# One PSUM bank per stage of the back part, and four banks that gather aggregation tiles during the pipeline

**Profiler page.** How to read it: one execution, slowest core, us unless ns; L and a number is a source line. 1 busy time by engine, 2 the same in 40 slices (tenths; PEclk the granted TensorE clock), 3 DMA queues, 4 the chain that set the end, 5 groups by cost and what they waited for, 6 DMA issues and landing times.

```text
span 668.0 us, 21657 instructions
## 1 busy us (share of the span) xinstructions
PE 573.3 (86%) x9669; PEld 480.3 (72%) x9669; DVE 552.9 (83%) x698; ACT 498.0 (75%) x376; POOL 104.5 (16%) x179
## 2 busy tenths in 40 slices
PE   0379995395999989989999999899889889999998
PEld 0245563395999989989899999899889734444443
DVE  3699996579999998999998999989997469996322
ACT  3469992999999999999989998997910267886000
POOL 2455650200000000000100400000000145542000
PEclk9989999598999989999989999999999999999999
DMA  7367871110011011211011011011006100000222
GB/s 232 147 220 242 291 277 50 82 66 31 36 66 45 24 67 46 86 66 64 5 66 67 3 65 66 4 66 66 3 2 217 40 0 2 1 2 1 94 79 79
DMA packets 14529, 51.18 MB, mean 77 GB/s; under 512 B 2273, under 2 KB 2529, under 8 KB 10337
## 3 DMA queue, kind: packets, MB, share of 16 engines
q1 hardware_dynamic: 14432, 49.72, 21.0%
HBM read 45.39 MB, written 4.33 MB: 74 GB/s over the span
## 4 chain that ended last, share of the span: by engine, by line
DVE 44%; PE 28%; ACT 10%; issue 10%; DMA 4%; POOL 2%; SPq 1%; DVEq 0%; POOLq 0%; ACTq 0%
DVE region L728 13%; PE bank L939 10%; DVE region L720 8%; PE bank L956 8%; ACT region L497 8%; PE bank L943 5%; DVE sums L737 5%; DMA region<-in_x 3%; PE bank L911 3%; DVE sums L750 2%; DVE region L814 2%; DVE vtmp L764 2%; DVE vparts L846 1%; DVE lnst L816 1%; DVE region L826 1%
## 5 line engine op out<-in xcount | busy, mean ns | idle before, releaser
L939 PE MATMUL bank<-vparts,region 128*128 128x132 f16 x4096 | 374.1, 223 | 42.1 <-DVE sums L737 26.0
L939 PEld LDWEIGHTS bank<-vparts,region 128*128 128x128 fp8e4 x4096 | 369.5, 98 | 45.8 <-issue 45.6
L943 PE MATMUL bank<-vparts,adjT 128*128 128x66 f16 x4096 | 373.4, 194 | 1.3 <-issue 1.3
L943 PEld LDWEIGHTS bank<-vparts,adjT 128*128 128x128 fp8e4 x4096 | 367.4, 99 | 0.4 <-issue 0.4
L497 ACT ACTIVATE region<-s1row,sharps 128x2048 fp8e4<-128x2048 f32 x184 | 349.4, 1989 | 16.1 <-DMA s1row<-s_rows 12.4
L728 DVE TENSOR_TENSOR region<-region,adjT 128x2048 uint32<-128x2048 uint32 x64 | 146.4, 2288 | 12.6 <-ACT region L497 11.5
L720 DVE TENSOR_SCALAR region<-s1row,negs 128x2048 uint8<-128x2048 f32 x72 | 91.4, 1279 | 0.6 <-DMA s1row<-s_rows 0.6
L737 DVE TENSOR_REDUCE sums<-bank 128x132 f32<-128x264 f32 x128 | 49.4, 425 | 19.2 <-PE bank L943 19.2
L956 PE MATMUL bank<-region,adjT 128*128 128x512 f16 x256 | 56.1, 379 | 0.0
L956 PEld LDWEIGHTS bank<-region,adjT 128*128 128x128 fp8e4 x256 | 25.0, 98 | 30.2
L911 PE MATMUL bank<-region,vtmp 128*128 128x512 f16 x192 | 44.8, 383 | 0.0
(11 more groups left out here) (129 smaller groups left out, 555.0 us busy)
## 6 DMA issues: line engine op xcount, KB each, us to landing
region<-in_adj SPq DMA_DIRECT2D x16, 1024.0 KB, 5.9
s1row<-s_rows SPq DMA_DIRECT2D x16, 1024.0 KB, 4.6
region<-in_x SPq DMA_DIRECT2D x16, 256.0 KB, 3.3
region<-in_x SPq DMA_DIRECT2D x4, 1024.0 KB, 9.7
out_x<-s1row SPq DMA_DIRECT2D x16, 256.0 KB, 2.0
region<-in_L_gnn_W_seq SPq DMA_DIRECT2D x1, 1024.0 KB, 8.3
vparts<-in_L_gnn_W_out SPq DMA_DIRECT2D x1, 1024.0 KB, 8.3
vparts<-in_L_gnn_weight SPq DMA_DIRECT2D x1, 1024.0 KB, 5.2
```

The source lines that it names most:

```text
L939: pe.matmul(bank[b][:, q * HC:(q + 1) * HC], masks[:, j % SLOTS, key, tile], vparts[:, j % 2, key, :], start=key == 0 and q == 0, stop=Fal ...
L943: ins = pe.matmul(bank[b][:, q * HC + 2 * C:(q + 1) * HC], adjT8[:, key, tile], vparts[:, j % 2, key, 2 * C:HC], start=False, stop=key == ...
```

**Starting point.**

| quantity | value |
|---|---|
| time, median of 3 runs | 669.71 us (668.64 to 670.41) |
| the profiled execution's own time | 669.74 us |
| its span | 668.0 us |
| TensorE (PE) busy | 573.3 us, 86% |
| VectorE (DVE) busy | 552.9 us, 83% |
| ScalarE (ACT) busy | 498.0 us, 75% |
| GpSimd (POOL) busy | 104.5 us, 16% |
| aggregation products (L956) | 256, from 604.0 us on, 56.1 us busy |

**Task.**

```python
h = relu(layernorm(x))
seq = (h @ W_seq).reshape(2048, 16, 32)
scores = leaky_relu(seq.a1[:, None] + seq.a2[None, :]) + (1 - adj) * -65500
hidden = softmax(scores) @ seq                 # for each of the 16 heads
x = x + elu(hidden @ W_out + b_out)

h = relu(layernorm(x))
xq = round(min(h / act_alpha, 1) * 15)         # 4-bit activations
support = relu((xq @ weight_q) * deltas)       # weight_q: 3-bit weights
supq = round(min(support / act_alpha2, 1) * 15)
x = x + (adj @ supq) * (act_alpha2 / 15)
```

**Modification.** The two banks of each of the four stages become one: bank 0 for the hidden transposes, bank 1 for the W_out product, bank 2 for the activation transposes, bank 3 for the second layer's product. A stage's next tile waits until the bank has been read out. Output tile t of the aggregation gathers in bank (t + 4) % 8, so tiles 0 to 3 use banks 4 to 7; from step 10 on, each step adds what supq allows to these four tiles. The table `EARLY` now holds tiles 4 to 7, in banks 0 to 3 when those stages have ended.

```diff
@@ -249,8 +249,10 @@
 
         C_STEPS = NT + 8
 
-        EARLY = {NT + 1: [(0, 8)], NT + 2: [(1, 9)], NT + 3: [(0, 10), (2, 8)], NT + 4: [(1, 11), (3, 8)],
-                 NT + 5: [(2, 12), (0, 12)], NT + 6: [(3, 13), (1, 13)], NT + 7: [(0, 14), (2, 14)]}
+        OPEN = 4
+
+        EARLY = {NT + 1: [(4, 8)], NT + 2: [(5, 9)], NT + 3: [(4, 10), (5, 10)], NT + 4: [(4, 11), (5, 11)],
+                 NT + 5: [(6, 12)], NT + 6: [(6, 13), (4, 13), (5, 13)], NT + 7: [(7, 14), (4, 14)]}
 
         @block.sync
         def _(sp):
@@ -535,7 +537,7 @@
                     act.wait_ge(hidp_ready, u + 1)
                     if u >= 2:
                         act.wait_ge(zsum_ready, u - 1)
-                    act.activation(hidT[:, u % 2].rearrange("p l c n -> p (l c) n"), bank16[u % 2], ACT.Copy
+                    act.activation(hidT[:, u % 2].rearrange("p l c n -> p (l c) n"), bank16[0], ACT.Copy
                                    ).then_inc(hidT_ready, 1)
                 if t >= 1 and t + 1 < NT:
                     hidden_high(t + 1)
@@ -544,7 +546,7 @@
                     act.wait_ge(supp_ready, u + 1)
                     if u >= 2:
                         act.wait_ge(sup_ready, u - 1)
-                    act.activation(us[:, u % 2, :], bank[6 + u % 2][:], ACT.Relu, scale=pc("sup_scale")).then_inc(us_ready, 1)
+                    act.activation(us[:, u % 2, :], bank[3][:], ACT.Relu, scale=pc("sup_scale")).then_inc(us_ready, 1)
                 u = t - 8
                 if 0 <= u < NT:
                     act.wait_ge(us_up, u + 1)
@@ -823,7 +825,7 @@
                     dve.wait_ge(zsum_ready, u + 1)
                     if u >= 2:
                         dve.wait_ge(e_ready, u - 1)
-                    dve.scalar_tensor_tensor(zs[:, u % 2, :], bank[2 + u % 2][:], pc("z_back"), brow[:], ALU.mult, ALU.add
+                    dve.scalar_tensor_tensor(zs[:, u % 2, :], bank[1][:], pc("z_back"), brow[:], ALU.mult, ALU.add
                                              ).then_inc(z_ready, 1)
                     dve.wait_ge(z_ready, u + 1)
                     dve.wait_ge(x1_loaded, 64)
@@ -839,7 +841,7 @@
                     dve.wait_ge(qTp_ready, u + 1)
                     if u >= 2:
                         dve.wait_ge(supp_ready, u - 1)
-                    dve.tensor_scalar(qT[:, u % 2], bank16[4 + u % 2][:, 0:KC, :], ACT_LEVELS, None, ALU.min).then_inc(qT_ready, 1)
+                    dve.tensor_scalar(qT[:, u % 2], bank16[2][:, 0:KC, :], ACT_LEVELS, None, ALU.min).then_inc(qT_ready, 1)
                 u = t - 7
                 if 0 <= u < NT:
                     dve.wait_ge(us_ready, u + 1)
@@ -848,7 +850,7 @@
                 dve.wait_ge(fin_full, t + 1)
                 if t >= 4:
                     dve.wait_ge(out_done[t % 4], 16 * (t // 4))
-                dve.scalar_tensor_tensor(outs[:, t % 4, :], bank[t % 8][:], fscale[:, t:t + 1], x1[:, t, :],
+                dve.scalar_tensor_tensor(outs[:, t % 4, :], bank[(t + OPEN) % 8][:], fscale[:, t:t + 1], x1[:, t, :],
                                          ALU.mult, ALU.add).then_inc(fin_done, 1)
 
         @block.tensor
@@ -953,7 +955,7 @@
 
                 pe.wait_ge(sup_ready, upto)
                 for jt in range(added[t], upto):
-                    ins = pe.matmul(bank[t % 8][:], adjT8[:, jt, t * P:(t + 1) * P], supq[:, jt, :],
+                    ins = pe.matmul(bank[(t + OPEN) % 8][:], adjT8[:, jt, t * P:(t + 1) * P], supq[:, jt, :],
                                     start=jt == 0, stop=jt == NT - 1)
                 if upto == NT:
                     ins.then_inc(fin_full, 1)
@@ -965,55 +967,60 @@
                 u = t - 5
                 if 0 <= u < NT:
                     pe.wait_ge(qb_ready, u + 1)
-                    if u < 2:
-                        pe.wait_ge(evac_done, H * NB + 5 + u)
+                    if u < 1:
+                        pe.wait_ge(evac_done, H * NB + 3)
                     else:
-                        pe.wait_ge(qT_ready, u - 1)
+                        pe.wait_ge(qT_ready, u)
                     for c in range(KC):
-                        ins = pe.transpose(bank16[4 + u % 2][:, c, :], qb[:, u % 2, c * P:(c + 1) * P], identh[:])
+                        ins = pe.transpose(bank16[2][:, c, :], qb[:, u % 2, c * P:(c + 1) * P], identh[:])
                     ins.then_inc(qTp_ready, 1)
                 u = t
                 if u < NT:
                     pe.wait_ge(hid_low, u + 1)
-                    if u < 2:
-                        pe.wait_ge(evac_done, H * NB + 1 + u)
+                    if u < 1:
+                        pe.wait_ge(evac_done, H * NB + 1)
                     else:
-                        pe.wait_ge(hidT_ready, u - 1)
+                        pe.wait_ge(hidT_ready, u)
                     for part in range(2):
                         for c in range(KC):
-                            ins = pe.transpose(bank16[u % 2][:, part * KC + c, :], hid16[:, u % 2, part, c * P:(c + 1) * P],
+                            ins = pe.transpose(bank16[0][:, part * KC + c, :], hid16[:, u % 2, part, c * P:(c + 1) * P],
                                                identh[:])
                     ins.then_inc(hidp_ready, 1)
                 u = t - 6
                 if 0 <= u < NT:
                     pe.wait_ge(qT_ready, u + 1)
                     pe.wait_ge(wq_ready, 1)
-                    if u < 2:
-                        pe.wait_ge(evac_done, H * NB + 7 + u)
+                    if u < 1:
+                        pe.wait_ge(evac_done, H * NB + 4)
                     else:
-                        pe.wait_ge(us_ready, u - 1)
+                        pe.wait_ge(us_ready, u)
                     for c in range(KC):
-                        ins = pe.matmul(bank[6 + u % 2][:], qT[:, u % 2, c, :], wq[:, c, :], start=c == 0, stop=c == KC - 1)
+                        ins = pe.matmul(bank[3][:], qT[:, u % 2, c, :], wq[:, c, :], start=c == 0, stop=c == KC - 1)
                     ins.then_inc(supp_ready, 1)
                 u = t - 1
                 if 0 <= u < NT:
                     pe.wait_ge(hidT_ready, u + 1)
-                    if u < 2:
-                        pe.wait_ge(evac_done, H * NB + 3 + u)
+                    if u < 1:
+                        pe.wait_ge(evac_done, H * NB + 2)
                     else:
-                        pe.wait_ge(z_ready, u - 1)
+                        pe.wait_ge(z_ready, u)
                     for c in range(KC):
                         for n, (a, b) in enumerate(THREE):
-                            ins = pe.matmul(bank[2 + u % 2][:], hidT[:, u % 2, a, c, :], wout16[:, c, b, :],
+                            ins = pe.matmul(bank[1][:], hidT[:, u % 2, a, c, :], wout16[:, c, b, :],
                                             start=c == 0 and n == 0, stop=c == KC - 1 and n == 2)
                     ins.then_inc(zsum_ready, 1)
 
+                for tile in range(OPEN):
+                    if t >= 10:
+                        if added[tile] == 0:
+                            pe.wait_ge(evac_done, H * NB + OPEN + tile + 1)
+                        aggregate(tile, t - 9)
                 for tile, upto in EARLY.get(t, ()):
-                    if tile < 2 and added[tile] == 0:
-                        pe.wait_ge(hidT_ready, NT)
-                    elif added[tile] == 0:
-                        pe.wait_ge(z_ready, NT)
+                    if added[tile] == 0:
+                        pe.wait_ge((hidT_ready, z_ready, qT_ready, us_ready)[tile - OPEN], NT)
                     aggregate(tile, upto)
+            for tile in range(OPEN, 2 * OPEN):
+                pe.wait_ge((hidT_ready, z_ready, qT_ready, us_ready)[tile - OPEN], NT)
             for t in range(NT):
                 if t >= 8:
                     pe.wait_ge(fin_done, t - 7)
```

**Forecast.** VectorE was taken to bound the pipeline, TensorE alone the end after it drained. Savings of 6.0 - 1.6 - 1.2 = 3.2 us, less some tenths at the seams, left 2.9: 666.8 us, range 664.8 to 669.4.

**Outcome.** The edit cost 2.9% of the run time.

| quantity | before | after |
|---|---|---|
| time, median | 669.98 us (6 runs) | 688.90 us (6 runs) |
| ratio | | 1.0293, 95% interval 1.0262 to 1.0324 |
| the profiled execution's own time and span | 669.74, 668.0 us | 688.19, 686.4 us |
| TensorE busy | 573.3 us | 577.5 us |
| aggregation products | 256 | 256 |

The change made the kernel 19 us slower; 666.8 us was predicted. Lines from the back part on are two higher in the new kernel: L975, L986, L998 and L1009 are the products and transposes that were L973, L984, L996 and L1007, L540 and L549 are ScalarE's L538 and L547.

The account below looks back on a forecast made before the run.

Parts of the forecast that it names:

- VectorE holds the pipeline at 4.76 us a step, TensorE has 4.13 us of work in it: Back part, from about 530 us: VectorE busy 19.59 of 20 us sets the step; TensorE idles about 0.63 us of each.
- The W_out bank makes TensorE wait for VectorE, once and not per step: Output layer's products in the pipeline: waiting for VectorE's eviction puts TensorE about 1.2 us later against VectorE, once.
- The other three banks are read out in time: Pipeline stages besides the output layer's product: their single banks were claimed to be read out in time; no size given.
- Seven steps grow by 0.23 us: Pipeline steps 10 to 16: with four gathered products TensorE needs 4.99 us against VectorE's 4.76, 1.6 us more together.
- 28 products move out of the drain and save 6.0 us: Aggregation behind the pipeline: four products per step, 0.86 us, move into steps 10 to 16, leaving 6.0 us less behind it.
- as many as before: Drain, steps 17 to 21: 38 products between the last stages, an unchanged number, so no new hole expected there.
- The strongest way to a slower kernel, a late ScalarE and a loop over two steps, 670.5 us: Pipeline: late TensorE delays ScalarE's copy, exponential and VectorE's x1; 0.6 us more per step, growth 4.2 instead of 1.6 us.
- A kernel slower by over 0.3%: Whole kernel: the outcome of a time more than 0.3% above the kernel before, given a chance of 0.07.

**Why the prediction was wrong.**

The prediction was 666.8 us and faster; the kernel took 688.9 us, 19 us more than before. The main cause is a loop of waits that the single bank of the second layer's product makes with the program order of ScalarE. It was tested from both sides: with that one bank made single and nothing else changed, the kernel took 692.0 us against 671.3 before; with all single banks and the gathering of the new kernel, but ScalarE's read-out of that bank moved ahead of its copy of the hidden transposes, it took 668.0 us.

- *VectorE holds the pipeline at 4.76 us a step, TensorE has 4.13 us of work in it.* Right for the kernel before. With three of the stages on a single bank and the second layer's left on two, the step stayed at 4.76 us and the kernel at 671.4 us.
- *The W_out bank makes TensorE wait for VectorE, once and not per step.* Right in effect. With three stages on a single bank TensorE waited 0.47 us in each step for the eviction, out of time that it had idle, and the steps of 4.76 us did not grow. A step's first transposes began 2.54 us ahead of the eviction in the kernel before (584.92 and 587.46 us) and 1.28 us ahead of it there (566.74 and 568.02 us), so TensorE ran 1.26 us later against VectorE, where 1.2 had been forecast.
- *"The other three banks are read out in time."* This is the step that failed, for one of the three, the bank of the second layer's product: its wait was put at nothing, and no row was given for that. The timeline of the kernel before speaks against it already. In the step whose second-layer product (tile t-6) started at 586.23 us, ScalarE's instructions were:

```profile
586.43 1.02 ACT L538 ACTIVATE region<-bank 128x1024 f16<-128x1024 f16 x1 [0.72 <-PE bank L984]
...
587.35 0.62 ACT L512 ACTIVATE vparts<-seqh 128x512 f16<-128x512 f32 x1
...
587.87 0.68 ACT L547 ACTIVATE vparts<-bank,par 128x512 f32<-128x512 f32 x1
```

The last one reads out tile t-7 and ended at 588.55 us, 2.32 us after the product of the next tile had started: on one bank that product would have had to wait as long, and 2.30 us is what was measured. Nor can the read-out come earlier by itself. In ScalarE's program it stands behind the copy of tile t's hidden transposes (L538), and on TensorE these stand ahead of the product. With two banks the product asks for the read-out of two tiles back, which is done; with one bank it asks for one that can't start until TensorE's own transposes of the same step are copied. In the trace of the new kernel: transposes at 585.76 us, copy at 586.40, a second ScalarE instruction at 587.32, read-out at 587.84, product at 588.67. That is 2.91 us from transposes to product, where 0.45 is TensorE's own work, and it comes in each of the steps 7 to 15 (2.39 us in the last). The other two of the three banks, for both sets of transposes, were read out in time as forecast.
- *Seven steps grow by 0.23 us.* They did not: steps without gathered products took 6.58 us and steps with them 7.45, against 4.76. From the first transposes of step 7 to those of step 16 the kernel before took 599.20 - 557.03 = 42.17 us, the new one 623.94 - 556.64 = 67.30, so 25.1 more. Of these, 3.4 are half-speed clock (below), 5.2 the gathered products of six steps, and the 16.5 left are the loop.
- *28 products move out of the drain and save 6.0 us.* They moved: behind the last product of the second layer stand 190 in place of 219. Of the 29 one went into the drain itself (steps 17 to 20), which holds 38 where it held 37 and not "as many as before". TensorE had no hole there, and one of 0.84 us that the kernel before has in its drain closed. That is why the loss is 18.4 us between the spans and not 25.6: step 17 begins 25.6 us later (628.48 against 602.88 us), the drain is 0.9 us shorter and the products behind it take 6.3 us less. But within the loop they saved nothing net, since they had lengthened the steps by the same 6 us: without gathering in steps 10 to 16 the kernel took 689.5 us.
- *The strongest way to a slower kernel, a late ScalarE and a loop over two steps, 670.5 us.* It named the right engine and the wrong instruction. It followed how late TensorE would be, and not which of ScalarE's instructions the new waits name and what stands in front of them. A kernel slower by over 0.3% was given a chance of 0.07.

With the loop broken by the changed order, the rest of the prediction can be seen: steps of 4.99 us, TensorE without an idle moment from 580 to 610 us, and 668.0 us, a ratio of 0.997 (0.9938 to 1.0002) where 0.996 had been forecast (666.8 to 669.7); the interval holds both the forecast and no gain at all. The forecast growth of 1.6 us over seven steps was 2.85 there (step 17 began 4.39 us later than before, of which 1.54 stood already at step 10): in step 16, and in step 10 where TensorE also waited for VectorE, the gathered products took their full 0.86 us instead of filling idle time. Between the two profiled executions the span shrank by 2.8 us (668.0 to 665.2) where 2.9 had been forecast, and that closeness is luck: the 4.39 us lost up to step 17 were 1.6 more than the forecast's 2.8, and the closed hole and the one product more that left the end, neither of them forecast, gave most of it back.

The Trainium skill's page "Perfetto Trace Analysis", section "Optimizing Tensor Performance", says that independent matmul groups should rotate through different banks so that the evacuation of one overlaps the next group's matmuls. The traces agree for the second layer's product as ScalarE's program stood: its second bank was worth 20.7 us there (691.99 against 671.29 us). With the read-out moved ahead of the copy, four single banks took 668.0 us, and no cost of its missing second bank was left to measure. For the other three stages the second banks were worth nothing that the measurement resolves (ratio 1.0021, 0.9987 to 1.0056). The same page of the Trainium skill, section "Optimization Strategy", says that a gap which repeats on the engine that should be saturated can mean too few buffers; the 2.30 us in front of the product in every step is such a gap, and its cure was either the second bank or the order. The Trainium skill's page "PSUM — Partial Sum Buffer", section "Engine vs sequencer instructions", calls ScalarE's queue strictly first in, first out; the trace agrees, as the read-out with its input ready since the step before still began only after the copy, at 587.84 us.

**What to carry to other kernels.**

Before a double buffer becomes a single one, write down for each new wait which instruction ends it, and find both in the old timeline: here the read-out ended 2.32 us after the next tile's product had started, and that was the wait to come. Then walk that instruction's engine back in program order, which tells whether it can come earlier: if anything in front of it waits for the engine that is to wait, within the same step, the two engines run in series. Where such a loop is found, moving the read-out ahead of the instruction that waits cost nothing here (with two banks a ratio of 1.0014, 0.9987 to 1.004) and took the 20 us loss of the single bank away (668.0 in place of 688.9 us). Filler work that stands behind the wait fills none of it: the kernel took 688.9 us with 28 gathered products in the steps and 689.5 us without. Whether it would fill the gap in front of the wait no run here tried.

**What the runs showed of the hardware.**

TensorE's clock fell in two of the nine steps with the gap in front of the second layer's product. Windows of the new kernel (granted clock in the third column from the end):

```profile
560.00:570.00 10.00, 7.70 (x38) 3.46 (x37) 6.16 (x11) 4.99 (x8) 2.92 (x6) 0.83 0.00 1
...
600.00:610.00 10.00, 7.70 (x43) 3.70 (x42) 5.39 (x10) 4.04 (x6) 2.70 (x7) 0.83 0.00 0
```

and the two sets of 12 products in them, which take 2.75 us elsewhere:

```profile
560.92 4.16 PE L1009 MATMUL bank<-wout,region 128*128 128x512 f16 x12
...
604.42 4.44 PE L1009 MATMUL bank<-wout,region 128*128 128x512 f16 x12
```

A mean of 0.83 over 10 us is about 3.4 us at the lower level, 1.2 in place of 2.4 GHz. The clock fell 0.6 and 1.2 us after the end of a gap of 2.30 us, and came back while the 12 products ran; the step of the second one took 9.13 us in place of 7.45. Two such stretches cost 1.7 us each. The other seven steps had the same gap (1.78 us in the last) and kept the full clock, 1.00. Other steps were hit in other kernels with this gap: those at 561 and 576 us where the second layer alone had one bank, at 561 and 582 us where nothing was gathered in steps 10 to 16. Why those were hit no run here tells.

One VectorE instruction of each step took three times as long beside a GpSimd instruction. In the kernel before, VectorE's rounding of the second layer's values began 0.16 us after a GpSimd instruction and lasted past its end:

```profile
589.36 1.11 POOL L419 TENSOR_TENSOR vparts<-seqh,vparts 128x512 f16<-128x512 f32 x1
...
589.52 1.24 DVE L846 TENSOR_SCALAR vparts<-vparts 128x512 f32<-128x512 f32 x1
```

With the changed ScalarE order in the new kernel it took 1.24 us up to step 10. From step 11 on, where TensorE set the step, it started ahead of the GpSimd instruction and took a third:

```profile
590.06 0.42 DVE L848 TENSOR_SCALAR vparts<-vparts 128x512 f32<-128x512 f32 x1
...
590.27 1.19 POOL L421 TENSOR_TENSOR vparts<-seqh,vparts 128x512 f16<-128x512 f32 x1 [0.33 <-ACT vparts L514]
```

The Trainium skill's page "Perfetto Trace Analysis", section "Optimizing Scalar/DVE Operations", says that GpSimd and VectorE share an SBUF read port, which a VectorE operation of two ports locks. These rows fit that, and so does where the instruction ended: 0.29 us after the GpSimd instruction in the first pair, and 0.28 us after it in the new kernel, where it began half-way through (GpSimd 588.03 us and 1.12, VectorE 588.55 us and 0.88). No run here isolated it, and whether VectorE's 4.76 us a step would fall without the overlap is open.
